# Running maximum of layers 0 and 1 moved from GpSimd to VectorE, with another spread of the maxima and another preparation order

## The edit

`step_max` moves from GpSimd to VectorE: the same six operations on 128x16 elements, with the one that feeds the decay factor (`fall`) placed last instead of first. It is called in slot 5, right behind that slot's maxima. The 32 maxima are spread 6, 6, 6, 6, 6, 2, 0 over the slots instead of 5, 6, 6, 6, 5, 4, 0. In the preparation ahead of the steps, ScalarE rounds the key and value weights to their upper parts and VectorE forms the lower parts, VectorE instead of GpSimd forms the lower part of the first context chunk, two memsets move from GpSimd to VectorE, and TensorE waits for the split query and the value weights later than before. The loop counts are written differently (`BODY`, `LOOPS`) with the same number of turns.

```diff
     per = heads // DT
-    LOOPS = NCH // 2
+    BODY = 2
+    LOOPS = (NCH - 2) // BODY
     VW = 3 * dh + 1
     AW = 2 * dh + 1
     UW = per * P
     ACC, RING0, RINGS = 4, 5, 3
     FIRST = name == "l0x"
-    TOPS = (5, 6, 6, 6, 5, 4, 0)
+    TOPS = (6, 6, 6, 6, 6, 2, 0)
     PMAX = 2 * heads
...
-            chain(nc.gpsimd.memset(mcols[:], 0.0))
             chain(nc.gpsimd.memset(acc[:], 0.0))
-            chain(nc.gpsimd.memset(maxima[:], -3.0e38))
...
-            def step_max(i, st):
-
-                b = st % 2
-                at = count(i, 4, 4 * st)
-                old, new = maxima[:, b, :, 2], maxima[:, 1 - b, :, 2]
-                pool.wait_ge(top_ready, count(i, 1, st + 1))
-                nc.gpsimd.tensor_tensor(fall[:, b], old, new, ALU.subtract).then_inc(fall_ready, 1)
-                nc.gpsimd.tensor_tensor(negated[:], core.shift_row(heads), new, ALU.subtract).then_inc(max_step, 1)
-                if st > 0:
-                    pool.wait_ge(shift_in_psum, count(i, 2, 2 * st))
-                pool.wait_ge(max_step, at + 1)
-                nc.gpsimd.tensor_tensor(columns(0), by_rows(negated[:]), by_rows(zeros[:, 0:heads]),
-                                        ALU.add).then_inc(max_step, 1)
-                pool.wait_ge(max_step, at + 2)
-                nc.gpsimd.tensor_tensor(by_rows(rest[:]), by_rows(negated[:]), columns(0),
-                                        ALU.subtract).then_inc(max_step, 1)
-                pool.wait_ge(max_step, at + 3)
-                nc.gpsimd.tensor_tensor(columns(1), by_rows(rest[:]), by_rows(zeros[:, 0:heads]),
-                                        ALU.add).then_inc(max_step, 1)
-                pool.wait_ge(max_step, at + 4)
-                nc.gpsimd.tensor_tensor(columns(2), by_rows(rest[:]), columns(1),
-                                        ALU.subtract).then_inc(columns_ready, 1)
-
...
                     if t == LAST and more:
-                        step_max(i, st + 1)
                         prob_rest(i, st + 1, 0)
...
-            for k in range(DT):
-                lower(0, 0, k)
...
+            for hi, w in ((wkh, wk), (wvh, wv)):
+                for k in range(DT):
+                    nc.scalar.activation(hi[:, k], w(0, k), ACT.Copy).then_inc(weights_upper, 1)
             for n in range(2 * DT):
                 upper(0, 0, n)
...
             chain(nc.vector.memset(onesb[:], 1.0))
             nc.vector.tensor_copy(identb[:], ident).then_inc(ones_ready, 1)
+            chain(nc.vector.memset(maxima[:], -3.0e38))
+            chain(nc.vector.memset(mcols[:], 0.0))
             chain(nc.vector.memset(v[:, :, :, :, dh:dh + 1].rearrange("p a t h w -> p (a t h) w"), 1.0))
             norm.vector(dve, chain)
 
             for n, (hi, lo, w) in enumerate(((wkh, wkl, wk), (wvh, wvl, wv))):
+                dve.wait_ge(weights_upper, DT * (n + 1))
                 for k in range(DT):
-                    last = split(nc, hi[:, k], lo[:, k], w(0, k), chain)
-                    if k + 1 < DT:
-                        chain(last)
-                    elif n == 0:
-                        last.then_inc(weights_split, 1)
-                        dve.wait_ge(weights_split, 1)
-            last.then_inc(weights_split, 1)
+                    nc.vector.tensor_tensor(lo[:, k], w(0, k), hi[:, k].bitcast(F32),
+                                            ALU.subtract).then_inc(weights_split, 1)
+            for k in range(DT):
+                dve.wait_ge(hi_ready, 2 * k + 2)
+                nc.vector.tensor_tensor(clo[:, 0, k], ctxb[:, k], chi[:, 0, k].bitcast(F32),
+                                        ALU.subtract).then_inc(lo_ready, 1)
             dve.wait_ge(q_in_psum, 1)
...
+            def step_max(i, st):
+
+                b = st % 2
+                at = count(i, 4, 4 * st)
+                old, new = maxima[:, b, :, 2], maxima[:, 1 - b, :, 2]
+                dve.wait_ge(top_ready, count(i, 1, st + 1))
+                nc.vector.tensor_tensor(negated[:], core.shift_row(heads), new, ALU.subtract).then_inc(max_step, 1)
+                if st > 0:
+                    dve.wait_ge(shift_in_psum, count(i, 2, 2 * st))
+                dve.wait_ge(max_step, at + 1)
+                nc.vector.tensor_tensor(columns(0), by_rows(negated[:]), by_rows(zeros[:, 0:heads]),
+                                        ALU.add).then_inc(max_step, 1)
+                dve.wait_ge(max_step, at + 2)
+                nc.vector.tensor_tensor(by_rows(rest[:]), by_rows(negated[:]), columns(0),
+                                        ALU.subtract).then_inc(max_step, 1)
+                dve.wait_ge(max_step, at + 3)
+                nc.vector.tensor_tensor(columns(1), by_rows(rest[:]), by_rows(zeros[:, 0:heads]),
+                                        ALU.add).then_inc(max_step, 1)
+                dve.wait_ge(max_step, at + 4)
+                nc.vector.tensor_tensor(columns(2), by_rows(rest[:]), columns(1),
+                                        ALU.subtract).then_inc(columns_ready, 1)
+                nc.vector.tensor_tensor(fall[:, b], old, new, ALU.subtract).then_inc(fall_ready, 1)
...
                         for n in tops_of(t):
                             top(i, st + 1, t, n)
+                        if t == LAST - 1:
+                            step_max(i, st + 1)
...
                     if t < 2 and more:
                         key(i, st + 1, t + 2)
+                    if st < 0 and t == 0:
+                        pe.wait_ge(weights_split, 2 * DT)
                     if more:
                         value(i, st + 1, t)
+                    if st < 0 and t == 0:
+                        pe.wait_ge(q_ready, 1)
...
-            pe.wait_ge(weights_split, 1)
+            pe.wait_ge(weights_split, DT)
             key(0, 0, 0)
             key(0, 0, 1)
             pe.wait_ge(ones_ready, 1)
-            pe.wait_ge(weights_split, 2)
-            pe.wait_ge(q_ready, 1)
             slots(0, -1, True, True)
-            with pe.Fori(0, LOOPS - 1) as i:
```

More of the change, by code:

```diff
@@ L242, in narrow_attention @@
         ident = core.ident()
-        (ones_ready, weights_split, q_in_psum, q_ready, hi_ready, lo_ready, ctx_seen, k_in_psum, khi_ready,
+        (ones_ready, weights_upper, weights_split, q_in_psum, q_ready, hi_ready, lo_ready, ctx_seen, k_in_psum, khi_ready,
          v_in_psum, v1_ready, rest_ready, v2_ready, v_ready, top_in_psum, ring_free, top_ready, max_step, columns_ready,
@@ L246, in narrow_attention @@
          pv_done, o_ready, oT_in_psum, oT_ready, y_in_psum, chain_sem, pool_chain, ctx_in) = s.signals(
-            "ones_ready weights_split q_in_psum q_ready hi_ready lo_ready ctx_seen k_in_psum khi_ready "
+            "ones_ready weights_upper weights_split q_in_psum q_ready hi_ready lo_ready ctx_seen k_in_psum khi_ready "
             "v_in_psum v1_ready rest_ready v2_ready v_ready top_in_psum ring_free top_ready max_step columns_ready "
@@ L255, in count @@
         def count(i, per_step, extra):
-            return i * (2 * per_step) + extra
+            return i * (BODY * per_step) + extra
         def tile(st, t):
@@ L281, in _ @@
             pool.sem_inc(acc_free, 1)
-            chain(nc.gpsimd.memset(mcols[:], 0.0))
             chain(nc.gpsimd.memset(acc[:], 0.0))
-            chain(nc.gpsimd.memset(maxima[:], -3.0e38))
             def lower(i, c, k):
-                pool.wait_ge(hi_ready, i * (4 * DT) + (2 * (DT * c + k) + 2))
+                pool.wait_ge(hi_ready, count(i, 2 * DT, 2 * (DT * c + k) + 2))
                 nc.gpsimd.tensor_tensor(clo[:, c % 2, k], ctxb[:, k], chi[:, c % 2, k].bitcast(F32),
@@ L353, in slots @@
                         acc_scale(i, st)
-            for k in range(DT):
-                lower(0, 0, k)
             slots(0, -1, True, True)
-            with pool.Fori(0, LOOPS - 1) as i:
-                for st in range(2):
+            with pool.Fori(0, LOOPS) as i:
+                for st in range(BODY):
                     slots(i, st, True, True)
             for st in range(2):
-                slots(LOOPS - 1, st, st == 0, False)
+                slots(LOOPS, st, st == 0, False)
         @block.scalar
@@ L370, in upper @@
                 k, cols = n // 2, slice((n % 2) * BLK, (n % 2 + 1) * BLK)
-                act.wait_ge(ctx_in, i * 32 + 16 * (c + 1))
+                act.wait_ge(ctx_in, count(i, 16, 16 * (c + 1)))
                 if c > 1:
@@ L430, in _ @@
             slots(0, -1, True, True, True)
-            with act.Fori(0, LOOPS - 1) as i:
-                for st in range(2):
+            with act.Fori(0, LOOPS) as i:
+                for st in range(BODY):
                     slots(i, st, True, True, True)
             for st in range(2):
-                slots(LOOPS - 1, st, st == 0, False, False)
+                slots(LOOPS, st, st == 0, False, False)
         @block.vector
@@ L526, in seen @@
             def seen(i, c, k):
-                dve.wait_ge(ctx_in, i * 32 + 16 * (c + 1))
```

(17 more changed lines are left out.)

## What the kernel has to compute

```python
Q = split_heads(x1 @ Wq + bq, SQ)
K = split_heads(x2 @ Wk + bk, SK)
V = split_heads(x2 @ Wv + bv, SK)
scores = jnp.einsum('bhqd,bhkd->bhqk', Q, K) / jnp.sqrt(jnp.asarray(HEAD_DIM, Q.dtype))
attn = jax.nn.softmax(scores, axis=-1)
ctx = jnp.einsum('bhqk,bhkd->bhqd', attn, V)
return ctx @ Wo + bo          # after joining the heads
```

## Baseline

| what | value |
|---|---|
| time, median of 3 runs | 3432.34 us (3430.48 to 3435.28) |
| profiled execution, its time and span | 3433.92 us, 3432.1 us |
| busy share of the span: PE, DVE, ACT, POOL | 82%, 65%, 56%, 35% |
| DVE maxima of layer 0 (line 497) | 448 of 617 ns mean |
| DVE maxima of layer 1 (line 497) | 448 of 617 ns mean |
| shift matmuls, first and last start, layer 0 | 66.3 and 759.0 us |
| shift matmuls, first and last start, layer 1 | 947.3 and 1631.8 us |
| PE wait for the split query (line 151) ahead of layer 0's first slot | 3.0 us, once |

### One profiled run, no edit

One profiled execution on the slowest core, in us unless ns is written; L12 is line 12 of the kernel. 1 busy time (PEld: TensorE's weight loads), 2 busy tenths in 40 slices (PEclk: granted clock), 3 DMA queues, 4 the chain that ended last, 5 costly groups with the idle time before them and its releaser, 6 DMA issues. The chain is left out here.

```text
span 3432.1 us, 84090 instructions
## 1 busy us (share of the span) xinstructions
PE 2799.4 (82%) x32394; PEld 2166.1 (63%) x32394; DVE 2230.0 (65%) x3882; ACT 1920.7 (56%) x2960; POOL 1204.9 (35%) x1353
## 2 busy tenths in 40 slices
PE   6887878885788888888567774499999999999995
PEld 4666666663466666666423563287878787878874
DVE  6766767664566767767332585577777777777773
ACT  2665656662165666656400381176767676767772
POOL 3756657561256656656201230311111111111110
PEclk8998999996599999989689885599999999999997
DMA  2000000001000000000188451100000000000002
GB/s 105 23 12 23 12 23 23 12 2 46 32 13 23 12 23 23 12 23 2 52 326 331 133 171 68 32 13 13 13 14 13 13 13 13 13 13 13 2 2 80
DMA packets 33148, 153.39 MB, mean 45 GB/s; under 512 B 3328, under 2 KB 3584, under 8 KB 27392
## 3 DMA queue, kind: packets, MB, share of 16 engines
q1 hardware_dynamic: 30720, 141.63, 11.5%
q0 software_dynamic: 2048, 6.29, 0.6%
HBM read 147.78 MB, written 0.13 MB: 43 GB/s over the span
## 5 line engine op out<-in xcount | busy, mean ns | idle before, releaser
L1124 DVE TENSOR_TENSOR l3x_plo<-l3x_p,l3x_phi 128x512 f16<-128x512 f32 x392 | 290.6, 741 | 119.6 <-ACT l3x_phi L985 114.5
L307 POOL TENSOR_TENSOR l0x_plo<-l0x_p,l0x_phi 128x1024 f16<-128x1024 f32 x98 | 225.6, 2302 | 244.5 <-ACT l0x_phi L405 244.4
L307 POOL TENSOR_TENSOR l1x_plo<-l1x_p,l1x_phi 128x1024 f16<-128x1024 f32 x98 | 221.7, 2262 | 239.2 <-ACT l1x_phi L405 239.1
L984 ACT ACTIVATE l3x_p<-psum,l3x_unscale 128x512 f32<-128x512 f32 x392 | 269.3, 687 | 42.6 <-PE psum L1279 37.6
L877 POOL TENSOR_TENSOR l3x_negated<-l3x_shift,l3x_maxima 128x4 f32<-128x4 f32 x56 | 33.0, 590 | 716.7 <-DVE l3x_maxima L1110 716.7
L985 ACT ACTIVATE l3x_phi<-psum,l3x_unscale 128x512 f16<-128x512 f32 x392 | 267.3, 682 | 0.0
L404 ACT ACTIVATE l0x_p<-psum 128x1024 f32<-128x1024 f32 x196 | 201.2, 1027 | 112.2 <-PE psum L658 80.4
L404 ACT ACTIVATE l1x_p<-psum 128x1024 f32<-128x1024 f32 x196 | 201.2, 1027 | 107.4 <-PE psum L658 76.0
L497 DVE TENSOR_REDUCE l0x_maxima<-psum 128x1 f32<-128x448 f32 x448 | 248.0, 617 | 19.6 <-DVE l0x_vrest L486 13.5
L497 DVE TENSOR_REDUCE l1x_maxima<-psum 128x1 f32<-128x448 f32 x448 | 247.8, 617 | 18.6 <-DVE l1x_vrest L486 13.1
L1106 DVE TENSOR_REDUCE l3x_maxima<-psum 128x1 f32<-128x448 f32 x448 | 256.6, 614 | 0.3 <-PE psum L1253 0.2
(11 more groups left out here) (826 smaller groups left out, 9849.4 us busy)
## 6 DMA issues: line engine op xcount, KB each, us to landing
l1f_up<-w_up SPq DMA_DIRECT2D x32, 1024.0 KB, 11.5
l1f_down<-w_down SPq DMA_DIRECT2D x32, 512.0 KB, 10.5
l0x_ctx<-ctxT SPq DMA_DIRECT2D x14, 896.0 KB, 4.7
l1x_ctx<-ctxT SPq DMA_DIRECT2D x14, 896.0 KB, 4.7
l2x_ctx<-ctxT SPq DMA_DIRECT2D x28, 448.0 KB, 4.1
l2x_ctx<-ctx SPq DMA_DIRECT2D x28, 448.0 KB, 3.5
l3x_ctx<-ctxT SPq DMA_DIRECT2D x14, 896.0 KB, 4.7
l3f_w<-mlps SPq DMA_DIRECT2D x3, 2180.0 KB, 8.4
```

What stands on the lines that cost most here:

```text
L307: nc.gpsimd.tensor_tensor(plo[:, at % 2, UW:2 * UW], p32[:, 1], phi[:, at % 2, UW:2 * UW], ALU.subtract).then_inc(plo_pool, 1)
L984: nc.scalar.activation(shape(p32[:, at % 2]), src, ACT.Exp, scale=unscale[:, g:g + 1])
L1124: nc.vector.tensor_tensor(plo[:, at % 2], p32[:, at % 2], phi[:, at % 2], ALU.subtract).then_inc(plo_ready, 1)
```

## Forecast, written ahead of the run

TensorE waits at each step's end for columns late in GpSimd's queue; VectorE sets the pace ahead of it. Net 5.2 us over 28 steps, 146 us, plus 6 us preparation: 152 us less, 3280 us, range 3230 to 3322.

## Timing with the edit

The edit saved 3.3% of the run time.

The changed kernel took 3316.34 us (median of 4, 3311.21 to 3339.22) against 3432.81 us for the kernel before (median of 4): ratio 0.9674, 95% interval 0.9628 to 0.9719. That is 116 us less, where the forecast was 152 us less.

What follows compares the result with a forecast made beforehand.

Steps and rivals of the forecast that it cites:

- TensorE's wait for the columns of the new maximum: End of every step: TensorE's wait of about 5.2 us for the last column goes once GpSimd's queue is out of the chain.
- The sum per step: Each of 28 steps: 5.2 us wait plus 1.2 us clock minus 1.2 us added VectorE work, net 5.2 us, 146 us together.
- The six operations: On VectorE behind the maxima: about 0.20 us each, 1.2 us a step, columns ready before TensorE finishes the last value product.
- Moving two maxima to other slots: VectorE's slots in a step: moving two maxima leaves VectorE's sum unchanged; no time was put for it.
- What follows the shift: TensorE behind the removed wait: only a little pause for the copied rows, so 1.2 us of clock gain was counted.
- The clock: Behind the wait: 3.3 us at granted clock 0.50 would be 1.65 us at full clock; 1.2 us a step counted.
- The preparation: Ahead of the steps: may give back about the 3.0 us wait for the split query in each layer, 6 us.
- The other side: Busy GpSimd stretches each operation to 1.2 us: 7.2 us a step against 6.4 gained, about 3455 us; chance of slower 0.02.

## Looking back

### Why the forecast was right in direction and range, and 36 us too hopeful

**Main cause of the gain.** TensorE's wait for the columns of the new maximum, 5.2 us at the end of each of 28 steps, is what the change removed, as forecast. It fell to 0.58 us a step. The six small operations had stood at the end of GpSimd's queue, behind work on values and probabilities that they do not need. GpSimd's rows at the end of one step of layer 0 in the kernel before, whose maximum was there at 271.85 us:

```profile
273.53 2.44 POOL L307 TENSOR_TENSOR l0x_plo<-l0x_p,l0x_phi 128x1024 f16<-128x1024 f32 x1 [1.35 <-ACT l0x_phi L405]
275.94 0.63 POOL L297 TENSOR_TENSOR l0x_v<-l0x_vrest,consts 128x256 bf16<-128x256 f32 x1
276.65 0.66 POOL L300 TENSOR_TENSOR l0x_v<-l0x_vrest,l0x_v 128x256 bf16<-128x256 f32 x1
277.27 0.23 POOL L316 TENSOR_TENSOR l0x_fall<-l0x_maxima 128x16 f32<-128x16 f32 x1
```

Moving only their call one slot forward on GpSimd, with nothing else changed, gave 3304 us against 3435 us. Putting them back at the end of GpSimd's queue in the changed kernel gave 3411 us. So it is the place in the queue that pays, not the change of engine; VectorE at the old place was not tried.

**The sum per step was mis-sized.** The time lies inside the range of 3230 to 3322 us, but only 6 us below its upper end, and one of the four executions, at 3339 us, lay above it: the width of the range covered terms that were wrong. The forecast took 5.2 us for the wait, added 1.2 us for the clock and subtracted 1.2 us for the added work on VectorE: 5.2 us net. Layer 1 gained 5.0 us a step (52.7 to 47.6), layer 0 only 3.4 us (53.3 to 49.9). Three terms were off, and in layer 0 the clock with them (below).

- *The six operations.* They were priced at 0.20 us each, 1.2 us together, so that the columns would be there before TensorE ends the last value product. In a step where GpSimd was at work beside them, two of the six took 0.65 and 0.49 us, and together they took 2.0 us (2.15 us in every second step); the columns came 0.58 us late. With the old spread of the maxima put back, where GpSimd was idle beside five of the six, they took 1.37 us, and TensorE waited for them once in each layer.
- *Moving two maxima to other slots.* The forecast held that this leaves VectorE's sum unchanged, and put nothing for it. The sum of maxima is unchanged, but the move shifted VectorE against GpSimd: in five of layer 1's 13 steps the rest of the probabilities (`prob_rest`, half on VectorE and half on GpSimd) started 0.03 us later on VectorE than on GpSimd and took VectorE 3.17 us, where its half takes 1.22 us when it starts first. The old spread put back alone made the changed kernel faster, 3298 us against 3316 us.
- *What follows the shift.* The forecast let TensorE go on with no more than a little pause for the copied rows. But the next key product needs a bank of a ring of three, which VectorE gives back with the rest of the last value tile, and VectorE came to that late. A new wait of 2.64 us a step in layer 0 and 1.51 us in layer 1 took the place of the old one. In layer 0 a context reduction of 1.08 us stood in front as well; layer 1 has none, and that is why layer 0 gained less: with that reduction alone moved behind the shift, layer 0's step fell from 49.9 to 48.1 us, and layer 1's was 48.0 us.

With the old spread and that reduction moved behind the shift, the new wait fell to 8.1 us in layer 0 and 8.8 us in layer 1 over 13 steps each, the steps to 47.0 and 46.5 us, and the time to 3255 us. So the missing 36 us, and 25 us more, lay in the late end of VectorE's slot 5 (the last but one of a step's seven), which holds the six operations: 53 of these 61 us are in the steps of the two layers.

**The clock.** The forecast counted on most of a half-speed stretch behind the wait to go. In layer 0 it did not: behind the new pause the key product still ran at 0.50, that is 1.2 GHz, and the mean granted clock over the steps went from 0.92 to 0.93 only. In layer 1, with the shorter pause, it went from 0.92 to 0.97. With the old spread and the context reduction moved, it was 0.98 and 0.99. The Trainium skill, in "TensorE: Matmul & The Clock Gate", section "What's actually happening", puts it that TensorE is throttled by default and activity releases it. The trace agrees: the clock was 0.50 behind a pause of 3 us and 1.00 six us later, with TensorE at work in between (six key matmuls took 2.4 us at the former, twelve took 2.2 us at the latter).

**The preparation.** The 3 us forecast for each layer is small beside the rest and was not separated. In the changed kernel TensorE's wait for the split query (3.0 and 3.9 us) is gone, but a wait for the lower part of the keys stands in its place, 4.4 us in layer 0 and 1.8 us in layer 1. With the new preparation and spread and the six operations back on GpSimd, layer 0's first shift came at 65.5 us against 66.3 us before, less than forecast; in layer 1 the stretch from its normalisation to the first shift fell from 56.0 to 49.1 us, more than forecast, but part of that is two memsets that now run ahead of the normalisation.

**The other side.** The danger named, that sharing with GpSimd would stretch each small operation to 1.2 us, was the right mechanism with too high a price: 2.0 to 2.15 us for all six.

### What to carry to other kernels

When an engine waits for a short chain of small operations, look first at what stands ahead of them in their queue; moving the call forward on the same engine may do as much as a change of engine (here 3304 us against 3316 us). Behind the removed wait, follow the next thing that the freed engine needs (here a bank of a ring) to the operation that gives it back, and count everything that now stands in front of that operation. Where operations of VectorE and GpSimd overlap, which of the two starts first can decide which one is stretched (here 3.17 us against 1.22 us), so a move that leaves the sum of work unchanged can still cost time.

### What the runs showed of the hardware

VectorE's half of the rest of the probabilities, an operation with two inputs in SBUF, took 1.22 us at the end of a step of the changed kernel when it started ahead of GpSimd's half. Where it was stretched, it ended 1.08 us behind GpSimd's end, however late it had started: it took 3.17 us in five steps of layer 1, where it started 0.03 us behind, and 2.17 to 2.54 us in twelve steps of layer 0, where it started 0.66 to 1.03 us behind. It goes both ways: with VectorE first by 0.26 us, GpSimd's operation took 2.95 us instead of 2.12 us, and a 128x16 operation of GpSimd took 1.10 us instead of 0.23 us beside one of VectorE. At 0.03 us the order is no longer sure: in one step of layer 1 GpSimd's half has the earlier start by that much and was the one stretched, to 3.25 us. The Trainium skill, in "SBUF — State Buffer", section "SBUF: two separate sides", describes an exclusive lock on a shared port pair that whichever starts first holds for its whole instruction; the trace agrees, and shows the wait inside the duration of the blocked operation.

The executions of the changed kernel went from 3311.21 us at a mean granted clock of 0.911 to 3339.22 us at 0.902, while four of the kernel before lay between 3430.48 and 3435.28 us. One trace shows that such a difference can come from code that nothing changed: in the one with only the call moved forward on GpSimd (3319 us, where two of its executions took 3288 and 3290 us), layer 1's feed-forward block took 228.0 us at a granted clock of 0.78, in the changed kernel's 201.5 us at 0.94. What decides the clock there was not tried.

With the old spread and the context reduction moved, the steps between the first and the last still alternate: 45.2 to 45.4 us, and 47.7 to 50.8 us in the five steps of each layer that begin with the jump back of the two-step loop. What of that jump costs the time was not tried.
